# Split one-pass projections in a gated-linear-attention and mixture-of-experts layer

## The chip, the core and the metric

The kernel runs on one core of a Trainium2 chip. A core has TensorE (PE: matrix products into PSUM), VectorE (DVE), ScalarE (ACT), GpSimd (POOL) and a queue engine for transfers (SP). Each runs its own instructions in order and waits on semaphores that the others raise. Weight loads into TensorE's array are shown apart (PEld). The metric is the time of one launch on the device in microseconds, the median of the runs.

## What is computed

```
x: (2, 1024, 256); 8 heads; chunks of 128 positions
h  = layernorm(x)
q, k = h @ Wq, h @ Wk * scale            # 128 columns each
gk = log_sigmoid(h @ Wkg1 @ Wkg2 + b) / 16
v, g = h @ Wv, h @ Wg + bg               # 256 columns each
per chunk, per head:  c = cumsum(gk)
   o = tril((q*exp(c)) @ (k*exp(-c)).T) @ v  +  (q*exp(c)) @ S
   S = exp(c_last) * S + (k*exp(c_last - c)).T @ v
x2 = x + (silu(g) * normalise(o)) @ Wo
out = x2 + sum over kept experts of w_e * (silu(t @ G_e.T) * (t @ U_e.T)) @ D_e.T,  t = layernorm(x2)
```

The experts (8, of width 512) are chosen for each token by top-p over a softmax of the router's logits.

## The kernel before

All of it is float32. One attention step handles chunk n of both batch rows, 256 positions together. The sequence is software-pipelined by three helpers, one for each engine (`pe_step`, `vec_step`, `act_step`), called with the same n. A call does three things: it attends chunk n, projects chunk n + 1 (z for the decay, q, k, the gate g, v), and finishes chunk n - 1 (output product y, residual, second layernorm, router logits). Step -1 only projects, step 0 attends and projects, step 1 does all three, steps 2 to 6 are a hardware loop, step 7 attends and finishes, step 8 only finishes. After these come routing, the building of token lists, and the expert stage, which starts at about 180 us.

The order on each engine is written out by hand at the end of each helper. On TensorE a loop step is: first score pair, transposes of `k_end`, second score product, transposes of `xn` (`turn_x`), `update` (the state's 16 small products), `project_out` (y), `project_z`, `project_q`, scores of the second batch row, `project_k`, `from_state`, scores, `within(0)`, `project_g`, `within(1)`, transposes of `x2n`, `project_v`, `variance`, `route`. VectorE has in a step: `update_state`, first mask, residual, gate argument, next normalisation, decay scan, `normalise2`, second mask, `silu`, `decay` (q, k), `widen_state`, `gate_lower`, logits, `gate_out`. ScalarE has: copy of `k_end`, copy of the transposed xn (`turn_x`), the gate's logarithms, the decay's logarithms (`decay_logs`), squares of x2, sigmoid, `decays`, squares of the output, gate, copies of x2nT and v, `out_scale`.

`proj` is two products (the 256 inputs in two halves) of a 128x128 stationary operand and 256 moving columns. `keep_clock` issues products whose result nobody reads. The expert stage already works with operands split in two fp32r parts, a rounded high part (copied by ScalarE) and the rest as low part (subtracted by VectorE), and three products, high-high, high-low and low-high. The weights of the first expert are split in three parts between steps 0, 1 and 7 (`split_hi`, `split_lo`, 128x1024 elements each). `vec_step` takes a `look` in the first steps: statistics of chunks of x still to come.

## Time and profile before

| what | value |
|---|---|
| median of 3 runs | 434.06 us (434.0 to 435.42) |
| profiled execution, own time | 434.25 us |
| its span | 432.5 us |
| TensorE busy | 399.8 us, 92% |
| VectorE busy | 273.2 us, 63% |
| ScalarE busy | 205.4 us, 47% |
| mean granted clock of TensorE | 0.965 |

The span goes from the first to the last instruction of one profiled execution; its own time is 1.75 us longer. The granted clock is a share of 2.4 GHz; 0.5 is the lower of TensorE's two levels, 1.2 GHz. Products are pipelined: the end of one is modelled and overlaps the start of the next, so the distance from start to start is what a product costs in a row of them. Timelines list start, duration, engine, line, operation, output<-input, shape, count, and in brackets the idle time before and what ended it.

### The profile page before, as it was taken

Reading aid. Unit: us, or ns where it says so; the run is one execution under the profiler, and the core shown is the slowest. Engines: PE = TensorE matmul, PEld = TensorE weight load, DVE = VectorE, ACT = ScalarE, POOL = GpSimd, SP = SyncE. Lnnn points to the kernel's source line nnn. Section 1 sums busy time; section 2 is a strip of 40 time slices with the busy share of each in tenths; the row PEclk is TensorE's granted clock in tenths of the full one; section 3 lists DMA queues with packets and bytes.
Section 4 is the critical chain, followed back from the end, with each engine's and each line's share of the span. In section 5 each row is a group of like instructions: output and inputs, shape, how many; then the busy total and the mean of one; then the engine's idle time right before and its main releaser. Section 6 shows DMA issues by size and latency. Waiting matters only on the chain.

```text
span 432.5 us, 9253 instructions
## 1 busy us (share of the span) xinstructions
PE 399.8 (92%) x3241; PEld 356.5 (82%) x3242; DVE 273.2 (63%) x609; ACT 205.4 (47%) x432; POOL 148.4 (34%) x134
## 2 busy tenths in 40 slices
PE   7989999999999787399999999999999999999970
PEld 6866777777776577399999999999999999999970
DVE  3597786686676758467467675674576684565330
ACT  1568657557555421054464554554463544643430
POOL 4000000000000000426556565575565564565552
PEclk9999999999998799689999999999999999999995
DMA  6700010010010124103725527336317337233332
GB/s 195 259 1 27 26 49 24 24 49 24 24 49 2 49 55 147 51 26 55 215 46 140 112 49 209 53 72 190 49 28 207 55 62 209 46 51 63 57 62 28
DMA packets 29196, 33.92 MB, mean 78 GB/s; under 512 B 5926, under 2 KB 23280, under 8 KB 29168
## 3 DMA queue, kind: packets, MB, share of 16 engines
q0 software_dynamic: 9888, 13.39, 18.0%
q1 hardware_dynamic: 17296, 19.08, 13.0%
q10 hardware_dynamic: 1984, 1.08, 0.9%
q8 instruction: 17, 0.28, 0.3%
q14 instruction: 11, 0.09, 0.1%
HBM read 23.33 MB, written 10.95 MB: 79 GB/s over the span
## 4 chain that ended last, share of the span: by engine, by line
PE 82%; DVE 6%; ACT 3%; issue 3%; DMA 2%; POOL 1%; POOLq 1%; DVEq 0%; ACTq 0%
PE pS L1181 7%; PE pVY L951 7%; PE pS L1183 6%; PE pS L1182 6%; PE pVY L1216 5%; PE pVY L1218 5%; PE pVY L1217 5%; PE pS L974 3%; PE pZ L951 3%; PE pQK L951 3%; PE pGate L951 3%; PE pX L1203 3%; PE pQK L1181 3%; PE pGate L1182 3%; PE pGate L1183 3%
## 5 line engine op out<-in xcount | busy, mean ns | idle before, releaser
L271 POOL DMA_INDIRECT xg<-token_rows,idx_g x56 | 58.7, 1048 | 216.4 <-issue 177.8
L283 POOL DMA_INDIRECT out_dram<-ybuf,idx_s x50 | 85.3, 1705 | 60.4 <-ACT ybuf L496 48.4
L1181 PE MATMUL pS<-xhi,whi 128*128 128x256 f32 x200 | 60.0, 300 | 2.1 <-DVE xlo L868 1.9
L1216 PE MATMUL pVY<-whi,hhi 128*128 128x256 f32 x200 | 59.2, 296 | 0.6 <-DVE hlo L893 0.6
L1182 PE MATMUL pS<-xlo,whi 128*128 128x256 f32 x200 | 57.4, 287 | 0.0
L1183 PE MATMUL pS<-xhi,wlo 128*128 128x256 f32 x200 | 57.3, 287 | 0.0
L1218 PE MATMUL pVY<-whi,hlo 128*128 128x256 f32 x200 | 56.2, 281 | 0.0
L1217 PE MATMUL pVY<-wlo,hhi 128*128 128x256 f32 x200 | 56.1, 281 | 0.0
L486 ACT ACTIVATE hhi<-hid 128x512 fp32r<-128x512 f32 x50 | 31.4, 629 | 43.8 <-DVE hid L888 43.5
L893 DVE TENSOR_TENSOR hlo<-hid,hhi 128x512 fp32r<-128x512 f32 x50 | 34.4, 688 | 19.0 <-ACT hhi L486 18.9
L1181 PEld LDWEIGHTS pS<-xhi,whi 128*128 128x128 f32 x200 | 38.7, 193 | 7.2 <-DVE xlo L868 5.3
L1182 PEld LDWEIGHTS pS<-xlo,whi 128*128 128x128 f32 x200 | 38.8, 194 | 0.0
L1183 PEld LDWEIGHTS pS<-xhi,wlo 128*128 128x128 f32 x200 | 38.8, 194 | 0.0
L1216 PEld LDWEIGHTS pVY<-whi,hhi 128*128 128x128 f32 x200 | 37.7, 188 | 0.8 <-DVE hlo L893 0.8
L1218 PEld LDWEIGHTS pVY<-whi,hlo 128*128 128x128 f32 x200 | 37.7, 189 | 0.0
L1217 PEld LDWEIGHTS pVY<-wlo,hhi 128*128 128x128 f32 x200 | 37.7, 188 | 0.0
L479 ACT ACTIVATE gact<-pS 128x512 f32<-128x512 f32 x25 | 15.0, 599 | 44.0 <-PE pS L1183 44.0
L888 DVE TENSOR_TENSOR hid<-gact,pS 128x512 f32<-128x512 f32 x25 | 17.2, 686 | 21.8 <-PE pS L1183 21.8
L540 DVE TENSOR_TENSOR wlo<-raw,whi 128x1024 fp32r<-128x1024 f32 x24 | 28.6, 1214 | 1.6 <-ACT whi L314 1.6
L888 DVE TENSOR_TENSOR hid<-gact,pGate 128x512 f32<-128x512 f32 x25 | 17.1, 685 | 18.3 <-PE pGate L1183 18.1
L1181 PE MATMUL pQK<-xhi,whi 128*128 128x256 f32 x100 | 28.4, 284 | 0.0
L510 ACT ACTIVATE xhi<-pX 128x512 fp32r<-128x512 f32 x25 | 15.0, 600 | 27.8 <-PE pX L1203 27.8
(180 smaller groups left out, 956.7 us busy)
## 6 DMA issues: line engine op xcount, KB each, us to landing
raw<-in_L_ffn_gate_w_dram SPq DMA_DIRECT2D x8, 512.0 KB, 3.8
raw<-in_L_ffn_up_w_dram SPq DMA_DIRECT2D x8, 512.0 KB, 5.2
raw<-in_L_ffn_down_w_dram SPq DMA_DIRECT2D x8, 512.0 KB, 6.5
out_dram<-x SPq DMA_DIRECT2D x8, 256.0 KB, 2.1
token_rows<-x2n SPq DMA_DIRECT2D x8, 256.0 KB, 2.2
xs<-in_L_attn_x_dram SPq DMA_DIRECT2D x2, 768.0 KB, 7.5
xg<-token_rows,idx_g POOLq DMA_INDIRECT x56, 2.9
out_dram<-ybuf,idx_s POOLq DMA_INDIRECT x50
```

What stands on the lines that cost most here:

```text
L271: e.indirect_dma_start(out=xg[:, u, :], out_offset=None, in_=rows[:, :], in_offset=bass.IndirectOffsetOnAxis(ap=idx_g[:, u:u + 1], axis=0) ...
L283: e.indirect_dma_start(out=sums[:, :], out_offset=bass.IndirectOffsetOnAxis(ap=idx_s[:, u:u + 1], axis=0), in_=ybuf[:, u * D:(u + 1) * D], ...
L486: e.activation(hhi[h][:], hid[h][:], ACT.Copy).then_inc(S[f"hhi_d{h}"], 1)
L888: e.tensor_tensor(hid[h][:], gact[h][:], pU[h], ALU.mult).then_inc(S[f"hid_d{h}"], 1)
L893: e.tensor_tensor(hlo[h][:], hid[h][:], hhi[h][:].bitcast(F32), ALU.subtract).then_inc(S[f"hlo_d{h}"], 1)
L951: last = e.matmul(dst, lhs(k), rhs(k), start=(k == 0), stop=(k == KD - 1))
L1181: e.matmul(out_c, whi[q][:, w], xhi[:, x], start=(k == 0), stop=False)
L1182: e.matmul(out_c, whi[q][:, w], xlo[:, x], start=False, stop=False)
L1183: last = e.matmul(out_c, wlo[q][:, w], xhi[:, x], start=False, stop=(k == KD - 1))
L1216: e.matmul(y, hhi[h][:, x], whi[q][:, w], start=opens, stop=False, skip_group_check=True)
L1217: e.matmul(y, hhi[h][:, x], wlo[q][:, w], start=False, stop=False, skip_group_check=True)
L1218: last = e.matmul(y, hlo[h][:, x], whi[q][:, w], start=False, stop=ends, skip_group_check=True)
```

## The change

In steps 1 to 6 the five projections (z, q, k, g, v) and the output product y are computed as three fp32r products with split operands (`proj3`) in place of one fp32 product. For that, the transposed xn is split as it leaves PSUM: ScalarE's copy gives the high part, a new subtraction on VectorE (`split_x`, behind `update_state`) the low part. `gated` is split in the same way (`split_gated` on both engines). Six weight matrices are split once, between steps 0 and 1 (`weight_hi`, `weight_lo`); the first expert's second part moves from before step 1 to behind it. On TensorE y moves from before z to behind q. `gate_lower` goes; the gate argument takes the minimum itself. In step 7 the state is no longer updated, both masks run before the residual, `from_state` stands between the first two score products, the variance goes to another bank and ahead of the transposes of x2n, and there are three short `keep_clock` calls; the one behind it is cut from 8 to 5. `gact` and `hid` of the expert stage lie in the memory of `masked`. The diff, without declarations and semaphore names:

```diff
-        gact = [sb(f"gact{h}", [P, 2 * B]) for h in range(2)]; hid = [sb(f"hid{h}", [P, 2 * B]) for h in range(2)]
+        gact = [masked[:, 0, h * 2 * B:(h + 1) * 2 * B] for h in range(2)]; hid = [masked[:, 1, h * 2 * B:(h + 1) * 2 * B] for h in range(2)]
...
+
+
+        def split_from(n):
+            return not (isinstance(n, int) and n < 1)
+        flat_of = lambda w: w[:].rearrange("p k n -> p (k n)")
...
-                    e.activation(xnT[:].rearrange("p k n -> p (k n)"), pX[:], ACT.Copy).then_inc(S["xnT_d"], 1)
+                    if split_from(n):
+                        e.activation(xnT_hi[:].rearrange("p k n -> p (k n)"), pX[:], ACT.Copy).then_inc(S["xnT_hi_d"], 1)
+                    else:
+                        e.activation(xnT[:].rearrange("p k n -> p (k n)"), pX[:], ACT.Copy).then_inc(S["xnT_d"], 1)
...
+
+                def split_gated():
+                    e.wait_ge(S["gated_d"], prv + 1)
+                    if not count(prv):
+                        e.wait_ge(S["y_ps"], prv)
+                    e.activation(gated_hi[:], gated[:], ACT.Copy).then_inc(S["gated_hi_d"], 1)
...
-                    e.activation(out_rstd[:].rearrange("p l n -> p (l n)"), pX[:], ACT.Ln, scale=1.0 / DV, bias=eps_col[:]).then_inc(S["out_log_d"], 1)
+                    e.activation(out_rstd[:].rearrange("p l n -> p (l n)"), pX[:] if project else pGate[:], ACT.Ln, scale=1.0 / DV, bias=eps_col[:]).then_inc(S["out_log_d"], 1)
...
-                if attend:
+                if attend and project:
                     take_k_end()
                 if project:
                     turn_x()
+                if finish and project:
+                    split_gated()
                 if attend:
                     gate_logs()
...
             act_step(0, True, True, False, scale=(3, stat_parts[3]))
+            def weight_hi(dst, src, done):
+                e.activation(flat_of(dst), flat_of(src), ACT.Copy).then_inc(S[done], 1)
+            e.wait_ge(S["wkg_d"], 1)
...
+            e.wait_ge(S["w_o"], 16)
+            weight_hi(wo_hi, wo, "wo_hi_d")
+            act_step(1, True, True, True, scale=(4, stat_parts[4]))
             split_hi(0, 0, 1)
-            act_step(1, True, True, True, scale=(4, stat_parts[4]))
...
                 def gate_argument():
-                    e.wait_ge(S["gate_low_d"], n + 1)
                     e.wait_ge(S["gate_log_d"], n + 1)
-                    e.tensor_tensor(sigm[:], gate_low[:], gate_log[:], ALU.subtract).then_inc(S["gate_arg_d"], 1)
+                    e.scalar_tensor_tensor(sigm[:], gate[:], 0.0, gate_log[:], ALU.min, ALU.subtract).then_inc(S["gate_arg_d"], 1)
+
+                def split_x():
+                    e.wait_ge(S["xnT_hi_d"], n)
+                    e.tensor_tensor(flat_of(xnT_lo), pX[:], flat_of(xnT_hi).bitcast(F32), ALU.subtract).then_inc(S["xnT_lo_d"], 1)
...
+
+                def split_gated():
+                    e.wait_ge(S["gated_hi_d"], prv + 1)
+                    e.tensor_tensor(gated_lo[:], gated[:], gated_hi[:].bitcast(F32), ALU.subtract).then_inc(S["gated_lo_d"], 1)
...
-                def gate_lower():
-                    e.wait_ge(S["gate_d"], KD * nxt + KD)
-                    e.tensor_scalar(gate_low[:], gate[:], 0.0, None, ALU.min).then_inc(S["gate_low_d"], 1)
...
+                if attend and project:
+                    update_state()
+                if project and split_from(n):
+                    split_x()
+                if finish and project:
+                    split_gated()
                 if attend:
-                    update_state()
                     mask(0)
+                if attend and not project:
+                    mask(1)
...
-                if attend:
+                if attend and project:
                     mask(1)
...
-                if project:
-                    gate_lower()
...
             vec_step(0, True, True, False, ahead=True, look=stat_parts[3])
+            def weight_lo(dst, src, hi, hi_done, done):
+                e.wait_ge(S[hi_done], 1)
+                e.tensor_tensor(flat_of(dst), flat_of(src), flat_of(hi).bitcast(F32), ALU.subtract).then_inc(S[done], 1)
+            weight_lo(wkg_lo, wkg, wkg_hi, "wkg_hi_d", "wkg_lo_d")
...
+            weight_lo(wo_lo, wo, wo_hi, "wo_hi_d", "wo_lo_d")
+            vec_step(1, True, True, True, ahead=True, look=stat_parts[4])
             split_lo(0, 0, 1)
-            vec_step(1, True, True, True, ahead=True, look=stat_parts[4])
...
+            def proj3(dst, lhs_hi, lhs_lo, rhs_hi, rhs_lo):
+                for k in range(KD):
+                    e.matmul(dst, lhs_hi(k), rhs_hi(k), start=(k == 0), stop=False)
+                    e.matmul(dst, lhs_hi(k), rhs_lo(k), start=False, stop=False)
+                    last = e.matmul(dst, lhs_lo(k), rhs_hi(k), start=False, stop=(k == KD - 1))
+                return last
...
+                def from_x(dst, w, w_hi, w_lo, cols=slice(0, HALF)):
+                    if split_from(n):
+                        return proj3(dst, lambda k: w_hi[:, k, cols], lambda k: w_lo[:, k, cols], lambda k: xnT_hi[:, k, :], lambda k: xnT_lo[:, k, :])
+                    return proj(dst, lambda k: w[:, k, cols], lambda k: xnT[:, k, :])
...
-                    e.wait_ge(S["gated_d"], prv + 1)
+                    e.wait_ge(S["gated_lo_d" if project else "gated_d"], prv + 1)
+                    if attend and not project:
+                        e.wait_ge(S["v_d"], n + 1)
                     for b in range(NB):
+                        if project:
+                            last = proj3(pVY[:, b * D:(b + 1) * D], lambda k: gated_hi[:, k, b * P:(b + 1) * P], lambda k: gated_lo[:, k, b * P:(b + 1) * P],
+                                         lambda k: wo_hi[:, k, :], lambda k: wo_lo[:, k, :])
+                            continue
                         last = proj(pVY[:, b * D:(b + 1) * D], lambda k: gated[:, k, b * P:(b + 1) * P], lambda k: wo[:, k, :])
...
-                    e.wait_ge(S["xnT_d"], nxt + 1)
+                    if split_from(n):
+                        e.wait_ge(S["xnT_lo_d"], n)
+                        if isinstance(n, int):
+                            e.wait_ge(S["wo_lo_d"], 1)
+                    else:
+                        e.wait_ge(S["xnT_d"], nxt + 1)
                     if attend:
                         e.wait_ge(S["z_log_d"], n + 1)
                         e.wait_ge(S["state_d"], two(n))
-                    proj(pZ[:, 0:NB * P], lambda k: wkg[:, k, :], lambda k: xnT[:, k, :]).then_inc(S["z_ps"], 1)
+                    from_x(pZ[:, 0:NB * P], wkg, wkg_hi, wkg_lo).then_inc(S["z_ps"], 1)
...
-                    proj(pQK[:, 0:NB * P], lambda k: wq[:, k, :], lambda k: xnT[:, k, :])
...
+                    from_x(pQK[:, 0:NB * P], wq, wq_hi, wq_lo)
...
-                    proj(pQK[:, NB * P:2 * NB * P], lambda k: wk[:, k, :], lambda k: xnT[:, k, :]).then_inc(S["qk_ps"], 1)
+                    from_x(pQK[:, NB * P:2 * NB * P], wk, wk_hi, wk_lo).then_inc(S["qk_ps"], 1)
...
-                        last = proj(pGate[:, m * 256:(m + 1) * 256], lambda k: wg[:, k, m * P:(m + 1) * P], lambda k: xnT[:, k, :])
+                        last = from_x(pGate[:, m * 256:(m + 1) * 256], wg, wg_hi, wg_lo, slice(m * P, (m + 1) * P))
...
-                        e.wait_ge(S["out_log_d"], n)
+                        e.wait_ge(S["out_log_d"], n if attend else n - 1)
...
-                        last = proj(pVY[:, b * D:(b + 1) * D], lambda k: xnT[:, k, b * P:(b + 1) * P], lambda k: wv[:, k, :])
+                        if split_from(n):
+                            last = proj3(pVY[:, b * D:(b + 1) * D], lambda k: xnT_hi[:, k, b * P:(b + 1) * P], lambda k: xnT_lo[:, k, b * P:(b + 1) * P],
+                                         lambda k: wv_hi[:, k, :], lambda k: wv_lo[:, k, :])
+                        else:
+                            last = proj(pVY[:, b * D:(b + 1) * D], lambda k: xnT[:, k, b * P:(b + 1) * P], lambda k: wv[:, k, :])
...
-                    if finish:
+                    if finish and project:
                         e.wait_ge(S["x2nT_d"], prv + 1)
-                    e.matmul(pX[:], head_block[:], out_sq[:].rearrange("p l n -> p (l n)"), start=True, stop=True).then_inc(S["var_ps"], 1)
+                    e.matmul(pX[:] if project else pGate[:], head_block[:], out_sq[:].rearrange("p l n -> p (l n)"), start=True, stop=True).then_inc(S["var_ps"], 1)
...
-                        e.wait_ge(S["state_d"], two(n))
+                        e.wait_ge(S["state_d"], two(n - 1))
+                        e.wait_ge(S["lg_d"], prv)
...
-                    turn_k_end()
+                    if project:
+                        turn_k_end()
+                    else:
+                        from_state()
                     score_pair(0, 1).then_inc(S["scores_ps"], 1)
                 if project:
                     turn_x()
-                if attend:
+                if attend and project:
                     update()
-                if finish:
+                if finish and not project:
                     project_out()
...
+                if finish and project:
+                    project_out()
                 if attend:
                     e.wait_ge(S["masked_d"], NB * n + 1)
                     score_pair(1, 0).then_inc(S["scores_half_ps"], 1)
                 if project:
                     project_k()
-                if attend and not count(n):
...
+                if attend and project and not count(n):
                     from_state()
+                if attend and not project:
+                    keep_clock(3, pGate)
                 if attend:
                     score_pair(1, 1).then_inc(S["scores_ps"], 1)
                     within(0)
+                if attend and not project:
+                    keep_clock(5, pGate)
                 if project:
                     if not attend:
                         e.wait_ge(S["w_g"], 16)
                     project_g()
                 if attend:
                     within(1).then_inc(S["out_ps"], 1)
+                if attend and not project:
+                    keep_clock(4, pGate)
+                    variance()
...
-                if attend:
+                if attend and project:
                     variance()
...
-            keep_clock(8)
+            keep_clock(5)
```

## Rows read from the trace of the kernel before

**Rows 1.** The page's busy times: us, share of the span, instructions.

```profile
PE 399.8 (92%) x3241; PEld 356.5 (82%) x3242; DVE 273.2 (63%) x609; ACT 205.4 (47%) x432; POOL 148.4 (34%) x134
```

**Rows 2.** Busy time by stretch: length, engines, clock, DMA; a loop step, step 1, step 7 on.

```profile
67.45:83.93 16.48, 16.48 (x129) 12.19 (x128) 11.67 (x28) 10.26 (x25) 0.00 (x0) 1.00 0.09 32
...
34.00:50.97 16.97, 16.54 (x129) 12.19 (x128) 13.84 (x36) 12.15 (x28) 0.00 (x0) 1.00 0.10 32
133.37:155.31 21.94, 18.66 (x124) 13.81 (x124) 16.67 (x33) 7.81 (x18) 0.00 (x0) 0.77 0.07 25
```

**Rows 3.** Timeline of TensorE in the loop step from 67.45.

```profile
69.69 0.43 PE L1004 MATMUL pZ<-v,k_end 128*32 128x64 f32 x16
70.05 1.99 PE L951 MATMUL pVY<-wo,gated 128*128 128x256 f32 x8
71.88 1.03 PE L951 MATMUL pZ<-xnT,wkg 128*128 128x256 f32 x4
72.74 1.03 PE L951 MATMUL pQK<-xnT,wq 128*128 128x256 f32 x4
...
79.41 0.64 PE L1037 MATMUL pO<-masked,v 128*32 128x128 f32 x16
```

**Rows 4.** Timeline of TensorE, expert stage: first and last of twelve products in a row.

```profile
231.30 0.28 PE L1181 MATMUL pS<-xhi,whi 128*128 128x256 f32 x1
...
232.61 0.29 PE L1183 MATMUL pS<-xhi,wlo 128*128 128x256 f32 x1
```

**Rows 5.** Timeline of VectorE in the same loop step.

```profile
70.19 0.47 DVE L639 SCALAR_TENSOR_TENSOR state<-state,decay_q,pZ 128x64 f32<-128x64 f32 x2 [0.60 <-PE pZ L1004]
...
72.27 0.42 DVE L626 SCALAR_TENSOR_TENSOR x<-pVY,xs 128x256 f32<-128x256 f32 x1 [0.48 <-PE pVY L951]
...
73.77 0.73 DVE L560 TENSOR_SCALAR xn<-xs,mean_var,rstd 128x256 f32 x2
...
75.98 0.74 DVE L664 TENSOR_SCALAR x2n<-x,negmean,rstd 128x256 f32<-128x256 f32 x2 [0.32 <-ACT rstd L363]
77.03 1.22 DVE L617 TENSOR_TENSOR masked<-pS,upto 128x1024 f32<-128x1024 f32 x1 [0.31 <-PE pS L974]
78.17 0.68 DVE L656 TENSOR_TENSOR gate_silu<-gate,sigm 128x512 f32<-128x512 f32 x1
...
81.48 0.43 DVE L696 TENSOR_SCALAR gate_low<-gate 128x512 f32<-128x512 f32 x1 [0.40 <-ACT gate L398]
```

**Rows 6.** A copy of that step on ScalarE, and the expert stage's two splitting groups.

```profile
69.79 0.60 ACT L335 ACTIVATE xnT<-pX 128x512 f32<-128x512 f32 x1 [0.83 <-PE pX L983]
...
L486 ACT ACTIVATE hhi<-hid 128x512 fp32r<-128x512 f32 x50 | 31.4, 629 | 43.8 <-DVE hid L888 43.5
L893 DVE TENSOR_TENSOR hlo<-hid,hhi 128x512 fp32r<-128x512 f32 x50 | 34.4, 688 | 19.0 <-ACT hhi L486 18.9
```

**Rows 7.** Timeline of ScalarE and VectorE in step 1.

```profile
35.36 1.04 ACT L314 ACTIVATE whi<-raw 128x1024 fp32r<-128x1024 f32 x1
...
36.83 1.22 DVE L540 TENSOR_TENSOR wlo<-raw,whi 128x1024 fp32r<-128x1024 f32 x1
...
42.78 1.38 DVE L546 BATCH_NORM_STATS2 stats<-xs 128x6 f32<-128x256 f32 x4
44.20 0.38 DVE L550 BATCH_NORM_AGGREGATE mean_var<-stats 128x2 f32<-128x6 f32 x4
```

**Rows 8.** Timeline of TensorE, VectorE and ScalarE in step 7.

```profile
135.69 3.46 PE L951 MATMUL pVY<-wo,gated 128*128 128x256 f32 x8
...
139.26 0.42 DVE L626 SCALAR_TENSOR_TENSOR x<-pVY,xs 128x256 f32<-128x256 f32 x1 [1.10 <-PE pVY L951]
...
143.23 1.21 DVE L617 TENSOR_TENSOR masked<-pS,upto 128x1024 f32<-128x1024 f32 x1
...
145.21 0.60 ACT L391 ACTIVATE out_sq<-pO 128x512 f32<-128x512 f32 x1 [2.11 <-PE pO L1037]
...
146.51 2.05 PE L1070 MATMUL pX<-out_sq,head_block 128*128 128x512 f32 x2 [0.78 <-ACT x2nT L410]
```

More of the change, by code:

```diff
@@ L82, in gla_moe_layer @@
         v = sb("v", [P, NB, D])
-        gate = sb("gate", [P, KD, NB * P]); gate_log = sb("gate_log", [P, KD, NB * P]); gate_low = sb("gate_low", [P, KD, NB * P]); sigm = sb("sigm", [P, KD, NB * P]); gate_silu = sb("gate_silu", [P, KD, NB * P])
+        gate = sb("gate", [P, KD, NB * P]); gate_log = sb("gate_log", [P, KD, NB * P]); sigm = sb("sigm", [P, KD, NB * P]); gate_silu = sb("gate_silu", [P, KD, NB * P])
         masked = sb("masked", [P, NB, H * P])
@@ L461, in _ @@
             act_step(0, True, True, False, scale=(3, stat_parts[3]))
+            def weight_hi(dst, src, done):
+                e.activation(flat_of(dst), flat_of(src), ACT.Copy).then_inc(S[done], 1)
+            e.wait_ge(S["wkg_d"], 1)
+            weight_hi(wkg_hi, wkg, "wkg_hi_d")
+            e.wait_ge(S["w_q"], 16)
+            weight_hi(wq_hi, wq, "wq_hi_d")
+            e.wait_ge(S["w_k"], 16)
+            weight_hi(wk_hi, wk, "wk_hi_d")
+            e.wait_ge(S["w_g"], 16)
+            weight_hi(wg_hi, wg, "wg_hi_d")
+            e.wait_ge(S["wv_d"], 1)
+            weight_hi(wv_hi, wv, "wv_hi_d")
+            e.wait_ge(S["w_o"], 16)
+            weight_hi(wo_hi, wo, "wo_hi_d")
+            act_step(1, True, True, True, scale=(4, stat_parts[4]))
             split_hi(0, 0, 1)
-            act_step(1, True, True, True, scale=(4, stat_parts[4]))
             with e.Fori(2, NCH - 1) as n:
```

21 lines of the change are left out of this document (16 added, 5 removed).

## The prediction

> **What bounds the kernel now.** I read the page's shares first, then the busy time cut by step, then the timelines of one loop step on TensorE, VectorE and ScalarE, then the first steps and the last one. TensorE is busy for 92% of the span [rows 1]. A loop step (there are five, n = 2 to 6, at 16.48 us each) has 16.48 us of busy TensorE in it, VectorE 11.67 and ScalarE 10.26, at full granted clock [rows 2]. So inside the loop TensorE never waits, and work taken from it is worth its whole time until another engine is late. Step 1 is 16.97 us long with 0.43 us of TensorE idle, and the stretch from step 7 to the last residual is 21.94 us at a mean clock of 0.77 [rows 2]. I number a loop step's events from its start at 67.45 (the first score product).
>
> The loop's slack has to be known too. VectorE waits in every step for the output product y, for the row scale and for the second score pair: 0.48, 0.32 and 0.31 us; the three idle stretches are marked in the rows [rows 5]. It follows TensorE closely and has little spare time between y and the second mask.
>
> **The price of a split product.** z and q are each two fp32 products of 256 columns, shown as four records. z starts at 71.88 and q at 72.74, so four records cost 0.86 us, 0.43 for one product [rows 3]. The same shape as fp32r runs in the expert stage: from 231.30 to 232.61 lie eleven steps, 0.119 us each [rows 4]. Three of them make 0.357, so a split saves 0.073 us per product. A step has 18 (z 2, q 2, k 2, gate 4, v 4, y 4): 1.31 us. With some 0.1 us of lead at a change of operand, which may go too, it is 1.43 at most; I use 1.31 to 1.43. The bound on the other side is half a record, 0.107 us (0.86 / 8), which would give 18 x 0.109 = 1.96 us; I take 0.119, which 24 products in a row show.
>
> The Trainium skill ("TensorE: Matmul & The Clock Gate", Back-to-back issue gap) gives 262 cycles at 2.4 GHz for 256 columns, an estimate of 0.109 us, and adds that pairs of weight load and product are set by both. By 0.109 a step would save 1.85 us, by the row 1.31; the row has the pairs that this change issues, so the sum goes by the row.
>
> **What the new order makes TensorE wait for.** The transposes of xn end, as ScalarE sees them, at 2.34 (69.79), and the copy takes 0.60 [rows 6], so the high part is there at 2.94. VectorE's state update runs 2.74 to 3.21 (70.19, 0.47) [rows 5]. Behind it stands the new subtraction of the low part, 128x512, 0.69 us like `hlo` [rows 6]: with the 0.08 us by which neighbours on VectorE overlap (the second mask ends at 78.25, the next starts at 78.17 [rows 5]) it ends at 3.82, and z can start at 3.9 with a hop of 0.1. TensorE is free at 2.6 (70.05, where y started) [rows 3]. Before, y's 1.83 us (70.05 to 71.88) covered the copy; now y stands behind q, so TensorE idles 1.3 us in front of z. Behind z wait q, y and all later products of the step. That alone eats the saving of a step.
>
> Then z and q, 0.71 each, to 5.33, and y, 12 x 0.119 with a lead of 0.11 (1.83 less eight records of 0.215), to 6.87. The second wait comes from y being late: the residual started 0.39 us after y's last slot (71.88 to 72.27) [rows 3, 5], so now at 7.26 in place of 4.82. On VectorE it stands ahead of the gate argument, the next normalisation, the decay scan, x2n and the second mask. From 72.27 to the end of that mask at 78.25 are 5.98 us with waits of 0.32 and 0.31 in them [rows 5]; without the waits 5.35, or 5.2 with two more overlaps. The mask ends at 12.45 to 12.6. TensorE by itself would reach the second masked product earlier: from q at 72.74 to that product at 79.41 are 6.67 us [rows 3], less q's 0.86 5.81, less 6 x 0.073 for k and gate 5.37, so 12.24. It waits another 0.2 to 0.35. Behind it the rest was 83.93 - 79.41 = 4.52 us, now 4.23 with the shorter v. A step ends at 16.65 to 16.8: I take 16.7, **0.2 us longer** than before. The sub-products on VectorE add 2 x 0.69 and lose `gate_low`'s 0.43 [rows 5], 0.95 us more work, which is inside the chain as told; the gate argument stays one pass over 512 columns, and I price it at no change (0.4 to 0.7 by the nearest rows). ScalarE's extra copy of `gated`, 0.63 [rows 6], lies in the gap it had before z's logarithms; if z came at once it would push them by 0.5. The store of x2 leaves 2.4 us later in a step and is waited for only by the next step's residual, 14 us on: no price. `gact` and `hid` in the space of `masked` are written long after the last mask: no price either. Step 6 normalises nothing ahead and loses 0.65 of the chain (73.77, two of 0.73 together) [rows 5]: 16.4.
>
> **The first steps.** Six high copies, 2304 columns together, stand on ScalarE behind step 0. From 1024 columns at 1.04 and 512 at 0.63 [rows 6, 7] comes 0.8 ns a column and 0.22 fixed: 3.15 us, about 2.55 with overlaps, in place of the 1.04 us copy of an expert part. Six subtractions on VectorE, from 1.22 and 0.69: 3.35, or 2.85 with overlaps. They start where the expert's subtraction started, 36.83 [rows 7], and end at 39.7; state update and low part follow, z starts at 40.9. A new loop step puts z at 3.9; here it is 6.9 after 34.00, **3.0 us** late, and nothing later in the step can give that back. Step 1 also does the statistics of the last chunks on VectorE between the scan and x2n, 42.78 to the end at 44.5 [rows 7]; they were free, and now are on the chain y to second mask: **1.7 us**. Step 1 is then 16.7 + 3.0 + 1.7 = 21.4 against 16.97: +4.45. The expert's part 1 now splits ahead of step 2: 1.14 us on VectorE (1.22 less an overlap), of which 0.60 falls in its wait for the state product [rows 5]: +0.5.
>
> **The last attention step.** State update, its transposes, copy and 16 products leave; none of them set the end there. Both masks now run before the residual (139.26, 5.9 after the step's start) [rows 8]; by the mask's 1.22 us and the y and score products ahead of the second one I estimate it 1.5 to 2.5 later. The second mask (143.23) comes earlier instead. The squares of the output (145.21, 11.8 after the start) [rows 8] waited for that mask's product; now they wait on ScalarE behind the squares of x2 and the sigmoid, which hang on the residual. The two orders hold the same VectorE work ahead of them, so I price the swap at 0. The bounds: -1.4 if the variance (2.05 us at half clock) [rows 8] and the products behind it run at full clock; +1.5 if y falls to half clock, since y now stands ahead of the second mask. The shorter warm-up run and the other bank for the variance are in these bounds.
>
> **The clock.** It fell in this trace at y of step 7, whose eight records took 3.46 us against 1.99 [rows 3, 8], after small products and a short idle. Step 1 now idles for some 4.4 us (update waits for `k_end` behind the six copies, then z). I add 1.5 us there, the loss that this y shows; bounds 0 and 3.
>
> **Sum**, against the profiled execution (span 432.5, own time 434.25; the median is 434.06, the same within 0.05%): step 1 +4.45, step 2 +0.5, steps 2 to 5 4 x 0.2 = +0.8, step 6 -0.1, step 7 on 0, clock +1.5: **+7.2, 441.5 us**. Without the clock term 440, with the bounds 438 to 444.
>
> **Rivals.**
> - *The clock falls in the loop too.* Speaks for it: from route to z TensorE would have scores, transposes, 16 small products and 1.3 us of idle; a stretch of that kind ended at half clock in step 7. Against: in five loop steps it never fell, though they have no idle. Each fall costs up to 1.5 us, two to five falls: 444 to 449.
> - *Faster: the split low part is there before TensorE is free.* Place: the wait in front of z. If copy and subtraction were covered, the second wait goes too, since all that hangs on z comes 1.3 earlier: a step of 15.05, 6 x 1.43 = 8.6 gained, 3.5 paid in front: 429. It decides where both waits together stay under some 0.85 us a step (6 x 0.58 pays the 3.5). The rows speak against it: the chain copy, subtraction is 1.3 long by itself.
> - *No change:* the loop gains some 0.5 a step (a shorter wait before the second masked product) and the statistics fit a gap, so that 3.5 in front is paid back: 432 to 436.
> - *Shorter pitch,* 0.107 in place of 0.119: y ends 0.35 earlier, a step is 16.4: 439.5. The 0.119 of 24 products in a row speaks against it. The Trainium skill's 262 cycles, named above, would be this case.
>
> **Chances.** Forecast 0.50 (438 to 444), clock in the loop 0.20, shorter pitch 0.03, no change 0.12, faster 0.15. The measurement can tell about 0.5%, 2.2 us, from no change: faster 0.15, same 0.12, slower 0.73. The range leaves out the faster case and the top of the clock case: 432 to 448.
>
> **What would show it.** In the changed trace: 0.119 us between products of z and gate; VectorE's low part named as what ended 1.3 us of TensorE idle before z; the second mask named before the second masked product; loop steps of 16.6 to 16.9; in step 1 z some 6.9 us after the step's start. I am wrong if loop steps are 15 to 16, which would mean that the low part is not waited for, or if step 1 is under 19 us.

## The result, and the profile after

The changed kernel takes 445.93 us (median of 4 runs, 445.2 to 446.75) against 434.13 beside it on the same chip: a ratio of 1.0252 [1.0223, 1.0281], **11.8 us slower**. The forecast was 441.5, range 432 to 448. The profiled execution took 445.85 us, its span is 444.1.

TensorE is busy just as long as before, but in a longer span [rows 1]: the loop steps hold about 1 us less of it each, the stretches where its clock fell hold more. Page of the changed kernel, busy us (share) and instructions:

```profile
PE 399.8 (90%) x3349; PEld 363.3 (82%) x3350; DVE 279.0 (63%) x617; ACT 211.4 (48%) x443; POOL 148.2 (33%) x134
```

The loss is found by cutting the span into steps, as in [rows 2]. Busy time by stretch of the changed kernel: step 1, step 2, a loop step (3 to 5 are alike), step 6, step 7 to the residual of step 8, and from there to the first copy of `xcur`. The columns are length, PE, PEld, DVE, ACT, POOL busy, granted clock, DMA share, GB/s.

```profile
33.74:56.59 22.85, 17.34 (x147) 13.84 (x146) 16.45 (x42) 14.36 (x34) 0.00 (x0) 0.85 0.07 24
56.59:75.44 18.85, 17.03 (x147) 13.67 (x146) 13.29 (x30) 11.77 (x27) 0.00 (x0) 0.91 0.09 30
75.44:92.34 16.90, 15.50 (x147) 12.17 (x146) 12.25 (x29) 10.93 (x26) 0.00 (x0) 1.00 0.09 31
126.15:142.80 16.65, 15.44 (x148) 12.15 (x147) 11.67 (x27) 10.82 (x26) 0.00 (x0) 1.00 0.09 32
142.80:165.05 22.25, 18.72 (x125) 14.66 (x125) 16.29 (x31) 7.34 (x17) 0.00 (x0) 0.85 0.07 24
165.05:189.83 24.78, 17.21 (x144) 16.41 (x142) 13.46 (x50) 3.70 (x9) 2.60 (x2) 0.81 0.34 99
```

The last stretch in the kernel before, same view:

```profile
155.31:178.17 22.86, 14.25 (x145) 13.31 (x143) 13.46 (x48) 3.70 (x9) 2.59 (x2) 0.97 0.35 106
```

| stretch | before | after | difference | forecast |
|---|---|---|---|---|
| step 1 | 16.97 | 22.85 | +5.9 | +4.45, and 1.5 for the clock |
| step 2 | 16.48 | 18.85 | +2.4 | +0.7 |
| steps 3 to 5 | 3 x 16.48 | 3 x 16.90 | +1.3 | +0.6 |
| step 6 | 16.48 | 16.65 | +0.2 | -0.1 |
| step 7 to residual of 8 | 21.94 | 22.25 | +0.3 | 0 |
| from there to first `xcur` | 22.86 | 24.78 | +1.9 | 0 |

The differences add up to 11.9 before rounding; the start and the expert stage were 0.3 shorter, which leaves the 11.6 between the spans.

**The loop step.** Timeline of TensorE in the step from 75.44 (start, us, engine, line, operation, tiles, and in brackets the idle time ahead and what ended it):

```profile
79.28 0.39 PE L1010 MATMUL pZ<-xnT_hi,wkg_hi 128*128 128x256 f32 x1 [1.19 <-DVE xnT_lo L692]
79.51 0.28 PE L1011 MATMUL pZ<-xnT_lo,wkg_hi 128*128 128x256 f32 x1
...
80.83 0.29 PE L1010 MATMUL pVY<-wo_hi,gated_hi 128*128 128x256 f32 x1
...
87.86 0.64 PE L1114 MATMUL pO<-masked,v 128*32 128x128 f32 x16 [0.18 <-DVE masked L654]
...
90.53 1.10 PE L1151 MATMUL pX<-out_sq,head_block 128*128 128x512 f32 x2
```

VectorE and ScalarE in the same step:

```profile
78.55 0.68 DVE L692 TENSOR_TENSOR xnT_lo<-pX,xnT_hi 128x512 fp32r<-128x512 f32 x1
...
82.65 0.42 DVE L663 SCALAR_TENSOR_TENSOR x<-pVY,xs 128x256 f32<-128x256 f32 x1 [1.69 <-PE pVY L1012]
...
83.54 0.69 DVE L688 SCALAR_TENSOR_TENSOR sigm<-gate,gate_log 128x512 f32<-128x512 f32 x1
...
86.59 1.22 DVE L654 TENSOR_TENSOR masked<-pS,upto 128x1024 f32<-128x1024 f32 x1
```

```profile
89.78 0.61 ACT L431 ACTIVATE x2nT<-pX 128x512 f32<-128x512 f32 x1
```

To be seen: z waits 1.19 us for VectorE's low part and starts 3.84 after the step's start (before, y stood there and the wait did not exist [rows 3]); the residual comes at 7.21 instead of 4.82 [rows 5]; the second masked product waits 0.18 for its mask; and the variance starts 0.19 after the end of v's last slot (90.22 + 0.12). ScalarE's copy of x2nT, which the variance waits for, has ended at 90.39; the trace names no wait there.

**Step 1.** TensorE and VectorE of the changed kernel:

```profile
37.99 0.66 PE L1076 MATMUL pZ<-v,k_end 128*32 128x64 f32 x16 [1.97 <-ACT k_end L356]
40.49 0.58 PE L1010 MATMUL pZ<-xnT_hi,wkg_hi 128*128 128x256 f32 x1 [1.84 <-DVE xnT_lo L692]
40.87 0.42 PE L1011 MATMUL pZ<-xnT_lo,wkg_hi 128*128 128x256 f32 x1
...
52.11 0.65 PE L1114 MATMUL pO<-masked,v 128*32 128x128 f32 x16 [1.68 <-DVE masked L654]
```

```profile
36.56 0.42 DVE L822 TENSOR_TENSOR wkg_lo<-wkg,wkg_hi 128x256 fp32r<-128x256 f32 x1
...
38.77 0.68 DVE L822 TENSOR_TENSOR wo_lo<-wo,wo_hi 128x512 fp32r<-128x512 f32 x1
...
48.51 1.38 DVE L583 BATCH_NORM_STATS2 stats<-xs 128x6 f32<-128x256 f32 x4
```

z starts 6.75 after the step's start and, having idled 1.97 and 1.84 us, runs at half clock: 0.213 us from one product to the next (40.87 to 41.09, and so on through q) instead of 0.12. The statistics hold up the second mask, and TensorE waits 1.68 for it.

### The profile page after: what moved, and what is told of

Same layout as the page of the kernel before. It is cut to its first block, busy times and chain, and to the rows that moved or that the text cites. A ratio compares the mean times of both kernels' runs of the same rounds, so it can differ in the third digit from the quotient of the medians.

```text
span 444.1 us, 9474 instructions
## 1 busy us (share of the span) xinstructions
PE 399.8 (90%) x3349; PEld 363.3 (82%) x3350; DVE 279.0 (63%) x617; ACT 211.4 (48%) x443; POOL 148.2 (33%) x134
## 4 chain that ended last, share of the span: by engine, by line
PE 69%; DVE 15%; issue 5%; ACT 4%; DMA 3%; POOL 1%; POOLq 1%; DVEq 1%; ACTq 0%
PE pS L1275 6%; PE pS L1277 5%; PE pS L1276 5%; PE pVY L1310 5%; PE pVY L1312 4%; PE pVY L1311 4%; PE pS L1017 3%; PE pX L1297 2%; PE pQK L1275 2%; PE pGate L1276 2%; PE pGate L1277 2%; DMA out_dram<-ybuf,idx_s 2%; PE pQK L1276 2%; PE pGate L1275 2%; PE pQK L1277 2%
## 5 line engine op out<-in xcount | busy, mean ns | idle before, releaser
L523 ACT ACTIVATE hhi<-masked 128x512 fp32r<-128x512 f32 x50 | 31.5, 630 | 44.2 <-DVE masked L942 43.9
L947 DVE TENSOR_TENSOR hlo<-masked,hhi 128x512 fp32r<-128x512 f32 x50 | 34.4, 689 | 19.2 <-ACT hhi L523 19.1
L516 ACT ACTIVATE masked<-pS 128x512 f32<-128x512 f32 x25 | 15.0, 599 | 43.8 <-PE pS L1277 43.8
L942 DVE TENSOR_TENSOR masked<-masked,pS 128x512 f32<-128x512 f32 x25 | 17.2, 686 | 20.6 <-PE pS L1277 20.5
L1017 PE MATMUL pS<-head_block,ident 128*128 128x128 f32 x164 | 26.3, 330 | 3.1 <-POOL head_block L252 3.1
L942 DVE TENSOR_TENSOR masked<-masked,pGate 128x512 f32<-128x512 f32 x25 | 17.1, 685 | 18.3 <-PE pGate L1277 18.1
```

The lines of the kernel that those rows point to most:

```text
L523: e.activation(hhi[h][:], hid[h][:], ACT.Copy).then_inc(S[f"hhi_d{h}"], 1)
L942: e.tensor_tensor(hid[h][:], gact[h][:], pU[h], ALU.mult).then_inc(S[f"hid_d{h}"], 1)
L947: e.tensor_tensor(hlo[h][:], hid[h][:], hhi[h][:].bitcast(F32), ALU.subtract).then_inc(S[f"hlo_d{h}"], 1)
L1017: e.matmul((pS if bank is None else bank)[:, 0:P], ident[:], head_block[:], start=True, stop=True)
```

## The experiments

Ratios are to the kernel before on the same chip; its medians there were 435.1 to 435.5.

### y whole again, and first

```diff
-                if finish and project:
-                    split_gated()
...
-                if finish and not project:
+                if finish:
                     project_out()
...
-                if finish and project:
-                    project_out()
```

(and no split of Wo and of `gated`). 

> The changed kernel with the output product y as before: one fp32 product from the whole gated, ahead of z; the other five projections stay split. Theory (the loop loses its saving to the wait for the low part of x ahead of z and to the late y): y's 1.83 us cover copy and subtraction again, no idle ahead of z, loop steps of 15.3 to 15.6 us in place of 16.9, step 1 of 17 to 19 in place of 22.9, 430 to 434 us. Rival (one-pass products in this mix save little, leads eat them): loop steps of 16.3 or more, 438 us or more.

Measured: 435.56 us, ratio 1.0007 [0.9981, 1.0034]. Step 1, a loop step, and step 7 to the residual of step 8:

```profile
33.46:52.00 18.54, 16.09 (x144) 12.17 (x143) 15.16 (x40) 13.17 (x32) 0.00 (x0) 1.00 0.09 30
...
67.69:83.39 15.70, 15.67 (x143) 12.24 (x142) 11.75 (x28) 10.20 (x25) 0.00 (x0) 1.00 0.10 33
...
130.49:154.75 24.26, 20.30 (x134) 15.21 (x134) 16.34 (x31) 7.35 (x17) 0.00 (x0) 0.86 0.06 22
```

y whole and in front is worth 1.20 us in each loop step (16.90 to 15.70): TensorE has no idle time left, and the loop step is 0.78 shorter than before the change. The edit changes y's place and its form together; no run has y split and in front, so the two are not told apart. The fourteen splits that remain save 0.056 us each, not 0.073. The loop step and the total lie just outside the expected 15.3 to 15.6 and 430 to 434. Step 7 starts 2.9 us earlier than before the change, but the stretches behind it are 24.26 and 24.74 long instead of 21.94 and 22.86: what the loop gains is given back at the end. In this profile the clock was 0.86 in both, and y of step 7 took 3.78 us, against 1.99 at full clock.

### The weight splits ahead of the first step

```diff
+            [the six weight_hi / weight_lo]
             act_step(-1, False, True, False, ...)
             ...
             act_step(0, True, True, False, ...)
-            [the six weight_hi / weight_lo]
```

> The changed kernel with the twelve weight splits ahead of step -1, in idle time of ScalarE and VectorE at about 7 to 13 us, in place of between steps 0 and 1. Theory (these splits hold up step 1's z by 3.0 us and make the clock fall there, 1.5 us): step 1 of 18 to 18.8 us in place of 22.85, z some 3.9 us after the start of step 1, loop steps unchanged at 16.9, 440 to 442 us. Rival (step 1 is long by the statistics in it or by its first run): step 1 above 21, 444 us or more.

Measured: 442.11 us, ratio 1.0159 [1.0139, 1.0179]. Step 1:

```profile
34.45:54.46 20.01, 17.00 (x148) 13.64 (x147) 13.65 (x36) 12.13 (x28) 0.00 (x0) 0.91 0.08 28
```

The step is 2.84 us shorter, against 3.0 forecast for the splits' delay. What stays over the loop's 16.90 is the statistics (1.7, forecast) and a clock that still fell (0.91). The range of 18 to 18.8 missed that last part. The last stretch, which the edit does not touch, was 1.5 us shorter in this profile (23.26 at a clock of 0.91).

### The high products of z and q first

```diff
-                    project_z()
...
-                    project_q()
...
+                        project_zq_high()
+                        project_zq_low()
```

(`project_zq_high` waits for xnT_hi, `project_zq_low` for xnT_lo.) 

> The changed kernel with z and q in another order: the eight products that need only the high part of x first, then the four with the low part. Theory (TensorE waits ahead of z for VectorE's subtraction): z starts 0.85 us earlier, z and q end at about 4.4 us after the step's start in place of 5.3, y and all behind it come earlier too, loop steps of 16.0 to 16.2, 440 to 442 us. Rival (the chain through VectorE from another side, or TensorE's own work, sets the step): steps within 0.2 of 16.9, 445 us.

Measured: 445.44 us (440.94 to 446.3), ratio 1.0194 [1.0137, 1.0251], too wide to weigh against the changed kernel. The loop step is plain: 16.48, 0.42 less, between the 16.0 to 16.2 of the theory and the rival's 16.7 or more. z now waits for something else:

```profile
95.67 0.36 PE L1089 MATMUL pZ<-xnT_hi,wkg_hi 128*128 128x256 f32 x1 [0.80 <-DVE state L676]
```

It starts 3.44 into the step instead of 3.84, and the trace names the state update on VectorE as what held it. So the wait for the low part is real, but another stands close behind it: 0.8 of the 1.19 us of idle time stay. The state update had ended at 95.42; the quarter of a microsecond from there to 95.67 is not explained.

### The idle stretches filled

```diff
+                    if isinstance(n, int) and n == 1:
+                        keep_clock(8, pGate)
                     update()
+                    if split_from(n):
+                        keep_clock(8 if isinstance(n, int) else 5, pGate)
```

(products that nobody reads, called fillers below.) 

> The changed kernel with products that nobody reads in TensorE's idle time: five ahead of z in the loop (1.1 us), eight ahead of the state product and eight ahead of z in step 1 (1.7 us each). Theory (the clock falls in steps 1 and 2 because TensorE idles there): clock 1.00 in steps 1 and 2, step 1 of about 21.4 and step 2 of about 17.4, loop steps 3 to 5 unchanged at 16.9, 442 to 443.5 us. Rival (these steps are long by waits alone, or the clock falls for another reason): 445 to 446 us.

Measured: 441.09 us (440.96 to 441.88), ratio 1.0133 [1.0116, 1.015]. Steps 1, 2 and a loop step:

```profile
34.34:55.66 21.32, 19.35 (x179) 15.85 (x178) 16.46 (x42) 14.37 (x34) 0.00 (x0) 1.00 0.08 27
55.66:73.02 17.36, 16.82 (x157) 13.35 (x156) 13.29 (x30) 11.77 (x27) 0.00 (x0) 1.00 0.09 31
73.02:89.92 16.90, 16.71 (x158) 13.34 (x157) 12.25 (x29) 10.94 (x26) 0.00 (x0) 1.00 0.09 31
```

The dependencies are untouched, the clock stays at 1.00, and steps 1 and 2 lose 1.53 and 1.49 us. That is the clock's share there, 3.0 us in all. The loop step does not move: it is bound by the waits, not by the clock. The total is below the expected 442 to 443.5: in this profile the last stretch, which the edit does not touch, was 1.6 us shorter too (23.20 at a clock of 0.92).

### y whole and weights early, together

Both edits. 

> The changed kernel with y left whole and first (as in the run of that alone) and the five remaining weight splits put ahead of the first step. If the two costs are separate they add up: step 1 at 18.54 - 2.84 = 15.7 us (20.01 against 22.85 was what the early splits gave by themselves), the loop step 15.7 as with y whole, and the total 435.6 - 2.8 = 432.8 us (431 to 434.5). Rival: what the early splits save in step 1 is given back by a fall of the clock at another place; then step 1 shows 15.7 to 16 but the total stays at 434.5 to 436, and the granted clock of a later stretch is below 1.00 where it was 1.00.

Measured: 430.88 us, ratio 0.9938 [0.9906, 0.997]. Step 1 is 16.38 (expected 15.7): TensorE waits 0.31 us for `gated` ahead of y and 0.26 for the second mask, behind the statistics; the loop steps have neither wait. All loop steps are 15.7. The total is 4.7 us below that with y whole alone, more than expected; step 1 gives 2.16 of it. In the profiles the rest lies in step 7 and the stretch behind it, 21.64 and 23.25 long at clocks of 0.92 and 0.93, against 24.26 and 24.74 at 0.86, with the same code.

### The same with the waits of the last two steps filled

```diff
-                    keep_clock(4, pGate)
+                    keep_clock(12, pGate)
                     variance()
...
+                if finish and not project:
+                    keep_clock(3)
                 if finish:
                     route()
```

(and 16 instead of 12 ahead of x2's transposes.) 

> The kernel before this one in the list with 15 more unread products in the waits of the last two steps: 8 ahead of the variance of step 7 (2.02 us idle there), 3 ahead of each router product (0.69 us idle), 4 ahead of the transposes of x2 in step 8 (1.0 to 2.0 us idle). If it is idle TensorE that costs the clock there, the granted clock stays at 1.00 from the variance of step 7 on, the 12 unread products behind step 8 take 2.9 instead of 4.8 us, and the total is 1.9 us below the kernel without them: about 431 us (429 to 432.5). Rival: the clock falls at its own times; the fillers then sit on the path or change nothing, and the total is 432.5 or more.

Measured: 429.73 us (428.39 to 433.7), ratio 0.9895 [0.9858, 0.9932]; the interval overlaps with that of the kernel without fillers, so the total is inconclusive. In its profile, an execution of 433.01, the last stretch is 22.88 long with the unread products at full clock, as expected; but the clock fell ahead of the fillers, from 130.9 to 137.4, behind 0.83 us of idle time before `from_state`, which the theory had not filled.

### The last-step part alone, on the kernel before

```diff
                     score_pair(0, 0).then_inc(S["scores_half_ps"], 1)
-                    turn_k_end()
+                    if project:
+                        turn_k_end()
+                    else:
+                        from_state()
...
                     within(1).then_inc(S["out_ps"], 1)
+                if attend and not project:
+                    keep_clock(4, pGate)
+                    variance()
                 if finish:
                     turn_x2()
```

(with the other edits of the change that concern step 7 only.) 

> The kernel before with only the last-step part of the change: no state update in step 7, both masks together, from_state and variance moved, the unread products with them. The forecast took this part as 0 us (-1.4 to +1.5): total 432.7 to 435.7 us, around 434.1. Rival: TensorE runs at half clock in two stretches of step 7 before the change (4 and 7 us) and in one of 7 us after it, so that this part by itself gains: the step from its first score product to the residual of step 8 falls from 21.9 to about 19, total about 431.

Measured: 438.63 us, ratio 1.0085 [1.005, 1.0119], outside what either theory gave. From step 7 to the residual of step 8, and the last stretch, in its profile:

```profile
135.82:156.85 21.03, 17.08 (x134) 13.11 (x134) 16.34 (x32) 7.34 (x16) 0.00 (x0) 1.00 0.08 26
156.85:181.43 24.58, 15.99 (x135) 15.20 (x133) 13.46 (x51) 3.70 (x9) 2.60 (x2) 0.86 0.34 99
```

The new step needs 21.03 us at a clock of 1.00, where the old one needed 21.94 at 0.77 [rows 2]. A step that hardly gains when its clock rises by a third has probably become longer in itself; the two orders at one clock come below. This execution, 436.96, was among the fastest of six (up to 440.84), and its span does not place the loss in the edit: of the 2.7 us over the kernel before, 2.4 lie ahead of step 1, where the clock fell in step 0 (0.89 from 20.60 to 36.41) in code that the edit leaves alone. Step 7 and the stretch behind it are 0.8 longer together.

### The changed kernel with the waits of its last two steps filled

The same filling edits on the changed kernel. 

> The changed kernel with the same 15 unread products in the waits of its last two steps and nothing else. If the half clock of 156.0 to 163.4 and of 170.3 to 177.9 us comes from the idle stretches ahead of them: clock 1.00 there, variance 0.6 instead of 1.15, the router product of step 7 1.06 instead of 1.87, the unread products 1.2 instead of 2.5 us and y 2.0 instead of 2.4 (3 us in step 7), and behind step 8 about 1.9 us, so 445.9 - 3.0 - 1.9 = 441 us (440 to 442.5). Rival: the 1.9 us behind step 8 have another cause than the clock; then that stretch stays at 24.5 us or more from the residual to the first copy of xcur, and the total is 443 us or more.

Measured: 443.65 us, ratio 1.0193 [1.0146, 1.024]. The two last stretches:

```profile
143.57:164.62 21.05, 19.54 (x156) 15.63 (x156) 16.34 (x31) 7.35 (x16) 0.00 (x0) 1.00 0.07 26
164.62:187.53 22.91, 14.72 (x149) 13.83 (x147) 13.47 (x50) 3.70 (x9) 2.60 (x2) 0.95 0.39 107
```

The total lies in the rival's range (443 or more), but the rival's sign, a last stretch of 24.5 or more, is absent. That stretch is back at 22.9: the +1.9 was the clock. In the changed kernel 12 unread products (24 records) took 5.26 us at half clock and held the count of kept tokens, whose flags were ready 1.6 us earlier; before, they took 2.92. Step 7 gave 1.2 of the expected 3.0. y of step 8 and its residual in this kernel:

```profile
161.43 1.99 PE L1005 MATMUL pVY<-wo,gated 128*128 128x256 f32 x8 [0.41 <-DVE gated L749]
```

```profile
164.38 0.32 DVE L644 SCALAR_TENSOR_TENSOR wts<-before,probs 128x96 f32<-128x96 f32 x1
164.62 0.40 DVE L663 SCALAR_TENSOR_TENSOR x<-pVY,xs 128x256 f32<-128x256 f32 x1
```

y has ended by 163.42 and its last slot by 163.26, when the fillers start, but the residual stands on VectorE behind the rest of the ranking until 164.62: at full clock VectorE is what is late.

### The residual of step 8 ahead of the ranking

On the kernel with y whole, early weights and filled waits:

```diff
+                if finish:
+                    residual()
                 if finish and not attend:
                     route_rank(0, 4)
                     route_keep(0)
-                if finish:
-                    residual()
...
                     else:
+                        keep_clock(3, pQK)
                         from_state()
```

> The kernel with y whole, early weight splits and the filled tail, with two edits: in step 8 the residual stands ahead of the rest of the ranking on VectorE (three instructions of 0.95 us and two short ones, behind which it waited 1.2 us after the end of y wherever the clock was full), and three unread products stand ahead of from_state in step 7 (0.83 us idle). If the ranking held the residual: the residual starts 0.4 us or less after the end of y and step 7 to the residual falls from 21.0 to 19.8 us at full clock; if the idle time ahead of from_state brought the fall of 130.9 to 137.4 us in that kernel's profile, the clock stays at 1.00 through step 7. Together about 427.5 us (426 to 429). Rival: the ranking is needed by the count of kept tokens that comes next, so what the residual gains the count loses: 429 to 430.5 us.

Measured: 428.9 us, ratio 0.9856 [0.9833, 0.9879]. Step 7 to the residual:

```profile
129.48:149.44 19.96, 19.29 (x152) 15.28 (x152) 14.08 (x28) 7.35 (x17) 0.00 (x0) 1.00 0.08 27
```

19.96 against an expected 19.8, with the clock at 1.00. The stretch behind it is 23.40, 0.5 longer than the 22.9 of the kernels with filled waits: a part of the gain goes to the ranking, as the rival had it.

### The old last step, on y whole and early weights

The last-step edits taken back. 

> The kernel with y whole and early weight splits, with the last attention step as before the change and no fillers. By the run of the last-step part alone (3.5 us slower than before, 438.63 against 435.11) it comes to 430.9 - 3.5 = 427.4 us (426 to 429). Rival: the 3.5 us belong to falls of the clock that depend on what came before, not to the step; in rows the new step is no longer than the old (21.0 to 22.3 against 21.9 us), so the total stays at 430 to 432.

Measured: 428.61 us (428.23 to 429.18), ratio 0.9844 [0.9822, 0.9865], against 0.9938 with the new last step: the old one is better here too, by 2.3 us in the medians and 4 in the ratios. Yet its stretch from step 7 to the residual is 22.07 at a clock of 0.77, 0.4 longer than the new one's 21.64 at 0.92, and the 1.2 us between the two profiled spans lie in the expert stage. The profiles alone don't order the two steps; the clock has to be equal for that.

### The changed kernel with the old last step

> The changed kernel with the last attention step as before the change, all else of the change kept. By the run of the last-step part alone it gains 3.5 us: 442.4 us (441 to 443.5), a ratio of about 1.017 to the kernel before. By the rows of the changed kernel it gains what the stretches behind step 7 lost, 0.33 + 1.92 = 2.25 us: 443.7 us, ratio 1.020. Rival: the step has no price of its own: 445 to 447 us, ratio 1.0225 to 1.028.

Measured: 444.42 us, ratio 1.0206 [1.0179, 1.0232], above the first expectation (442.4) and near the second (443.7, ratio 1.020); about 2 us less than the changed kernel's 1.0252, with intervals that just overlap. So most of the slowdown is in the splits and their order, and some 1.5 to 2 us, not clear of noise, in the last step.

### The old last step with filled waits

On the kernel with y whole, early weights and the old last step:

```diff
+                    if not project:
+                        keep_clock(8, pGate)
                     within(1).then_inc(S["out_ps"], 1)
...
+                if finish and not project:
+                    keep_clock(3, pGate)
                 if attend:
                     variance()
```

(with the residual of step 8 ahead of the ranking, and 16 unread products ahead of x2's transposes.) 

> The kernel with y whole, early weight splits and the old last attention step, with 8 unread products in the wait of 2.10 us ahead of the second within of step 7, 3 in each wait of 0.7 to 0.8 us for x2nT, 4 more ahead of the transposes of x2 in step 8, and the residual of step 8 ahead of the rest of the ranking. In the profile without fillers TensorE is at half clock from the variance of step 7 to y of step 8 (variance 2.05 instead of 1.1 us, eight unread products 3.8 instead of 1.9 in two records each, y 2.96 instead of 1.99) and again behind step 8 (unread products 4.18 instead of 2.92). If filled waits keep the clock there too, these come back: 2.9 + 1.2 = 4 us at most, some of it behind VectorE; 425.5 us (424.5 to 427.5) against 428.6. Rival: the fillers hold up the second within or the clock falls elsewhere: 428 to 430 us.

Measured: **425.66 us, ratio 0.9791 [0.9758, 0.9825]**, the fastest of all and 2% faster than the kernel before. Step 7 to the residual:

```profile
128.50:146.52 18.02, 16.80 (x146) 12.84 (x146) 14.32 (x30) 7.79 (x17) 0.00 (x0) 1.00 0.09 30
```

Both now run at a clock of 1.00 with the residual of step 8 ahead of the ranking, and the old order takes 18.02 where the new one takes 19.96. The unread products are not the same in the two. (The medians are 3.2 us apart; by the profiles 1.0 us of that lies ahead of step 1, where the code is alike.) ScalarE in step 7, first in the old order (step start 128.50), then in the new one (129.48):

```profile
139.13 0.60 ACT L412 ACTIVATE out_sq<-pO 128x512 f32<-128x512 f32 x1 [2.11 <-PE pO L1099]
139.69 0.60 ACT L431 ACTIVATE x2nT<-pX 128x512 f32<-128x512 f32 x1
141.56 0.69 ACT L444 ACTIVATE out_rstd<-pX,eps_col 128x512 f32<-128x512 f32 x1 [1.28 <-PE pX L1136]
```

```profile
141.76 0.58 ACT L412 ACTIVATE out_sq<-pO 128x512 f32<-128x512 f32 x1
143.99 0.60 ACT L431 ACTIVATE x2nT<-pX 128x512 f32<-128x512 f32 x1 [1.65 <-PE pX L1122]
144.49 0.68 ACT L444 ACTIVATE out_rstd<-pGate,eps_col 128x512 f32<-128x512 f32 x1
```

The logarithm that y waits for starts 13.06 us into the old step and 15.01 into the new one: 1.95, the whole difference. Half of it lies before the variance (11.93 against 12.91): with both masks ahead of it the residual comes at 8.53 instead of 4.68, and `out_sq` stands on ScalarE behind the squares and the sigmoid that hang on it. Part of that lateness can be the change's own unread products. TensorE and VectorE in the new order:

```profile
135.26 0.94 PE L1010 MATMUL pGate<-head_block,ident 128*128 128x128 f32 x6
136.12 0.70 PE L1033 MATMUL pS<-q_pair,k_inv 32*128 32x256 f32 x4
```

```profile
136.87 1.23 DVE L650 TENSOR_TENSOR masked<-pS,upto 128x1024 f32<-128x1024 f32 x1 [2.77 <-PE pS L1033]
```

Three of them (six records) stand for 0.86 us ahead of the last score product, VectorE idles 2.77 us for that product, and the mask and the residual wait behind it. No run takes these three out, so how the earlier half divides between the order and the unread products stays open. The other half lies behind the variance: it now runs ahead of the transposes of x2n, so their copy, which stands ahead of the logarithm on ScalarE, comes late. The Trainium skill ("TensorE: Matmul & The Clock Gate", Architectural detail: the array is 16× 32×32, not 1× 128×128) says that ScalarE takes its instructions strictly in order. The rows agree: the logarithm starts at 144.49, as the copy ends, although it could have started about a microsecond earlier: in the old order it came 1.13 us after the variance's start, which here would be 143.52. Both halves are read from these two traces; neither was tested by itself.

## Why the prediction was right, and where it was not

The direction and the mechanism of the loop held; the time came out within the range, but the forecast was 4.4 us low, because three terms were mis-sized: the clock, the loop step, and step 7 on, which stood at 0 and whose reason failed.

- *The price of a split product:* 0.119 us at full clock, as in [rows 4]: z's products in the changed kernel, each with its own weight load, lie 0.12 apart. The Trainium skill's 262 cycles ("TensorE: Matmul & The Clock Gate", Back-to-back issue gap), an estimate of 0.109 us, is for an isolated product and does not fit these rows. The saving per product was mis-sized: 0.056 and not 0.073 us (y whole and first). The first product of z, k, gate and v lies 0.20 to 0.23 from the next, so a lead of about 0.1 comes with each group; the forecast's upper figure let such leads go away.
- *The wait for the low part:* z forecast at 3.9, measured 3.84; y's end at 6.87, measured 6.82; the residual at 7.26, measured 7.21; the second mask as the cause of a wait of 0.2 to 0.35, measured 0.18, just under it. The chain stood where it was forecast, and y whole and in front gave 1.20 us a step. But the wait for the low part is not the only one there: with the high products first, the step gained only 0.42.
- *The loop step, +0.2:* measured +0.42. The failed term is the 4.23 us behind the second masked product, measured 4.48 (92.34 less 87.86): from that product to the variance the split v saves 0.13 and not 0.29, and from the variance to the step's end it takes 0.09 more. A wait of the variance for the copy of x2nT, which the forecast did not have, fits the first part and was not tested.
- *Step 1:* forecast 21.4 without the clock; 21.32 with the idle time filled. Its parts held: splits 3.0 (2.84 by moving them), statistics 1.7 (a wait of 1.68, of which a loop step has 0.18 too).
- *The clock, +1.5:* right for step 1 (1.53) and too small as a term. It fell again in step 2 (1.49) and behind step 8 (1.9): 4.9 in place of 1.5. That step 1 came out right is partly luck: in the profile of the changed kernel with the old last step, the same code took 23.68 in step 1 and 17.35, at a clock of 1.00, in step 2. The rival of a clock that falls in the loop got one of its falls, in step 2; steps 3 to 6 stayed at 1.00.
- *Step 7 on 0 (-1.4 to +1.5):* failed. "The same VectorE work ahead of them" was the wrong measure: the residual came 8.53 us into the step, 2.6 later than before, where the forecast had 1.5 to 2.5, and the instructions on ScalarE that hang on it came late. At a clock of 1.00 the new order, with its unread products, is 1.9 us longer. The profile of the changed kernel shows only +0.3, with a higher clock in this stretch in that execution (0.85 against 0.77).
- *The other rivals:* the faster one needed the wait to be covered. Putting y in front does that, and with early weight splits the kernel is 0.6% faster than before. No change is ruled out by 11.8 us. A shorter pitch was not seen.

What stays open: why the clock falls at different places from one profiled execution to the next, and what the new last step costs by itself in the changed kernel (1.5 to 2 us, intervals overlapping). In single profiles the clock fell in step 0 in two kernels whose step 0 is that of the changed or of the old kernel, and in step 7 of one kernel with filled waits; in step 2 of the changed code it fell in some and not in others. A stretch's cost at the clock could be shown here only by filling it.

## What to carry to other kernels

A product whose inputs have long been there is cover: y hid the way from transposes to copy and subtraction, and with y behind z the loop step grew by 0.42 us although eighteen products had become cheaper. Price a reordering on every in-order queue it touches, not on the engine where it is written: the masks and the variance moved on VectorE and TensorE, and the delay came out in ScalarE's logarithm, 1.95 us late. Compare two orders of a stage only at the same granted clock, and ask of each unread product what stands behind it.

## What the runs showed of the hardware that was not expected

- Unread products in the waits of the last two steps of the old order, with the residual ahead of the ranking, shorten step 7 to the residual from 22.07 at a clock of 0.77 to 18.02 at 1.00. The whole kernel gains 3 us in the medians (428.61 to 425.66). The kernel before has the same order there, also at 0.77, but was not run with them.
- The same unread products that keep the clock delay what stands behind them when the clock has fallen: 12 of them take 2.92 us at full clock and 5.26 in the changed kernel.
